# Second attention: the head groups as one written-out block with two buffers of keys and values, small work moved to ScalarE and GpSimd

### What is the reference?

```python
Q = (query @ Wq.T).reshape(B, QL, HEADS, HEAD_DIM)
K = kv_k.reshape(KV, HEADS, HEAD_DIM)
V = kv_v.reshape(KV, HEADS, HEAD_DIM)
scores = jnp.einsum('bqhd,khd->bhqk', Q, K) * SCALE
attn = jax.nn.softmax(scores, axis=-1)
out = jnp.einsum('bhqk,khd->bqhd', attn, V).reshape(B, QL, HIDDEN)
return out @ Wo.T
```

### Which lines change?

The four groups become one block in which all 16 batches are written out. Keys and values have two buffers each, and the next group is loaded straight into the one that is not in use, so the copies `kst[1]` to `kst[0]` and `vnext` to `vcur` and the clearing between groups are gone. The maxima of a batch end three key tiles before its end, not two, `maxp` is doubled, and the first two units of the following batch's maxima stand ahead of `turn_max` in the plan. ScalarE now copies the sums to `osb`, makes the first part of the split maxima and the copy `mres`, and copies the turned sums to SBUF; VectorE keeps one subtraction and the reciprocal, and GpSimd multiplies. The first product of maxima (batch 0) reads `kst[0]`. The last batch's turned sums stay with VectorE.

```diff
-            vnext = sb("vnext", [P, NKT, HG * DH], F32, l1)
-            vcur = sb("vcur", [P, NKT, HG, VC], F32, l1)
+            vcur = [sb(f"vcur{i}", [P, NKT, HG, VC], F32, l1) for i in range(2)]
+            aT = vcur[NG % 2][:].rearrange("p t h c -> p (t h c)")[:, 0:KD * S].rearrange("p (k s) -> p k s", k=KD)
...
+            turned = xn[:, 0:S // D, :].rearrange("p t d -> p (t d)")
             orec = sb("orec", [P, TB, HG], F32, l1)
-            maxp = sb("maxp", [P, 2, NP, TB, KEYS // 512], F32, l1)
+            maxp = sb("maxp", [P, 2, 2, NP, TB, KEYS // 512], F32, l1)
...
+            AHEAD = 3
+            BATCHES = NG * NB
+
+
+            def schedule():
+
+                plan = [[] for _ in range(BATCHES * NKT)]
+                for B in range(BATCHES - 1):
+                    begin, end = B * NKT - (AHEAD if B else 0), (B + 1) * NKT - AHEAD
+                    for u in range(NU):
+                        plan[begin + u * (end - begin) // NU].append(("max", B + 1, u))
+                for B in range(BATCHES - 1):
+                    plan[(B + 1) * NKT - AHEAD].append(("turn_max", B + 1, 0))
+                    plan[(B + 1) * NKT + 2].append(("turn_out", B, 0))
+                for b, kts in enumerate(FRONTS):
+                    for n, kt in enumerate(kts):
+                        plan[(BATCHES - 1) * NKT + kt].append(("front", b, n))
                  return plan
...
+            plan = schedule()
+            tail = ("turn_out", BATCHES - 1, 0)
+            flat = [e for ev in plan for e in ev] + [tail]
+
+
+            by_act = [e[0] in ("turn_max", "turn_out") and e is not tail for e in flat]
+            nth_taken = [by_act[:n + 1].count(by_act[n]) for n in range(len(flat))]
+
+            stage_in, score_mm, exp_done, value_mm, sums_taken, unit_mm, unit_taken, unit_act, mrow_act, outs_ready, out_done, late_in = \
+                group_sems = sems("stage_in score_mm exp_done value_mm sums_taken unit_mm unit_taken unit_act mrow_act outs_ready "
+                                  "out_done late_in")
+
+            def wait_unit(eng, n):
+
+                eng.wait_ge(unit_act if by_act[n] else unit_taken, nth_taken[n])
...
-            def run_scores(g, last):
...
-                        if not last:
-                            sp.wait_ge(keys_moved, PIECES)
-                            load_keys(sp, 1, g + 1, stage_in)
-                            sp.wait_ge(values_moved, PIECES)
-                            load_values(sp, g + 1)
...
+            with nc.Block() as block:
+                @block.sync
+                def _(sp):
+                    load_queries(sp, NB - 1, 0)
+                    for B in range(BATCHES):
+                        g, i = divmod(B, NB)
+                        if i == 0:
+                            if g:
+                                sp.wait_ge(score_mm, NKT * HG * B)
+                                load_queries(sp, NB - 1, g)
+                            if g + 1 < NG:
+                                load_keys(sp, (g + 1) % 2, g + 1, stage_in)
+                            else:
...
+                        if g + 1 < NG:
+                            if g and i == 0:
+                                sp.wait_ge(value_mm, NKT * B)
+                            load_values(sp, g + 1, i)
+                        if B + 1 < BATCHES:
+                            sp.wait_ge(rows_ready, B + 2)
+                            load_maxima(sp, (B + 1) % NB)
+                            sp.wait_ge(rows_in, 16 * 2 * QP * (B + 2))
+                        if g + 1 < NG and i < NB - 1:
+                            sp.wait_ge(score_mm, NKT * HG * (B + 1))
+                            load_queries(sp, i, g + 1)
+                    for b in range(NB - 1):
+                        store_rows(sp, b, NB)
+                        sp.wait_ge(rows1_out, 16 * (b + 1))
+                    sp.wait_ge(late_in, 16 * (4 * KD + 2))
+                def _(pool):
+                    for B in range(BATCHES - 1):
+                        pool.wait_ge(outs_ready, B + 1)
+                        g, i = divmod(B, NB)
+                        nc.gpsimd.tensor_tensor(out_rows(g, i), turned.rearrange("p (t h c) -> p t h c", t=TB, h=HG)[:, :, :, 0:DH],
+                                                orec[:].unsqueeze(3).to_broadcast([P, TB, HG, DH]), ALU.mult).then_inc(out_done, 1)
+                    for b in range(NB - 1):
+                        norm_pool(pool, NB + b, main)
...
                 def _(pe):
...
+                    for G in range(BATCHES * NKT):
+                        B, kt = divmod(G, NKT)
+                        if B and kt == 0:
+                            pe.wait_ge(rows_in, 16 * 2 * QP * (B + 1))
+                        one, two = halves(G)
+                        scores(B, kt, 0)
+                        for e in one:
+                            unit(*e)
+                        scores(B, kt, 1)
+                        if G:
+                            values(G - 1, 0)
+                        scores(B, kt, 2)
+                        for e in two:
+                            unit(*e)
+                        scores(B, kt, 3)
+                        if G:
+                            values(G - 1, 1)
+                    values(BATCHES * NKT - 1, 0)
+                    values(BATCHES * NKT - 1, 1)
+                    unit(*tail)
+
...
+                def _(act):
+                    units = 0
+
+                    def take_units(events):
+                        nonlocal units
+                        for kind, i, u in events:
                             base = 3 + 2 * (units % 2)
+                            if kind == "turn_max":
+                                act.wait_ge(unit_mm, units + 1)
+                                act.wait_ge(rows_in, 16 * 2 * QP * i)
+                                nc.scalar.copy(mrow[:, 0, :], ps[0:HG * TB, base, 0:P]).then_inc(mrow_act, 1)
+                                nc.scalar.copy(mres[:], ps[0:HG * TB, base, 0:P]).then_inc(unit_act, 1)
+                            elif kind == "turn_out":
+                                act.wait_ge(unit_mm, units + 1)
+                                if i:
+                                    act.wait_ge(out_done, i)
+                                nc.scalar.copy(turned, ps[:, base, :]).then_inc(unit_act, 1)
                             units += 1
 
+                    for G in range(BATCHES * NKT):
+                        B, kt = divmod(G, NKT)
+                        if B and kt == 1:
+                            act.wait_ge(value_mm, NKT * B)
+                            nc.scalar.copy(osb[:], ps[:, 7, :]).then_inc(sums_taken, 1)
+                        for j in range(HG):
+                            n = G * HG + j
                             act.wait_ge(score_mm, n + 1)
+                            if G >= 2 and j == 0:
                                 act.wait_ge(value_mm, G - 1)
                             nc.scalar.activation(pring[:, n % (2 * HG), :], ps[:, n % 3, :], ACT.Exp,
                                                  scale=float(DH) ** -0.5).then_inc(exp_done, 1)
+                            if j % 2:
+                                take_units(halves(G)[j // 2])
+                    act.wait_ge(value_mm, NKT * BATCHES)
+                    nc.scalar.copy(osb[:], ps[:, 7, :]).then_inc(sums_taken, 1)
...
                 def _(dve):
+                    ch = Chain(dve, steps[0])
+                    units = 0
+
+                    def unit(kind, i, u):
+                        nonlocal units
+                        base = 3 + 2 * (units % 2)
+                        if not by_act[units]:
                             dve.wait_ge(unit_mm, units + 1)
+                        if kind == "max":
+                            max_reduce(u, i, base).then_inc(unit_taken, 1)
+                            if u == NU - 1:
+                                wait_unit(dve, units)
+                                max_total(i).then_inc(max_done, 1)
+                        elif kind == "front":
+                            front_results(i, u, base)
+                        elif kind == "turn_out" and i == BATCHES - 1:
+                            view = ps[:, base, :].rearrange("p (t h c) -> p t h c", t=TB, h=HG)
+                            dve.wait_ge(out_done, BATCHES - 1)
+                            ch(nc.vector.reciprocal(orec[:], view[:, :, :, DH]))
+                            ch.wait()
+                            dst = out_rows(NG - 1, NB - 1)
+                            for t in range(TB):
+                                w = nc.vector.tensor_tensor(dst[:, t], view[:, t, :, 0:DH],
+                                                            orec[:, t, :].unsqueeze(2).to_broadcast([P, HG, DH]), ALU.mult)
+                            w.then_inc(unit_taken, 1)
+                        units += 1
+
+                    def rest_of_maxima(B):
+
```

(132 more changed lines are left out.)

298 lines of the change are left out of this document (76 added, 222 removed).

### What did one profiled run look like?

The page is one execution under the profiler, slowest core; times in us unless marked ns, Lnnn a source line. Parts: engine busy times, 40 slices in busy tenths (PEclk is TensorE's granted clock), DMA queues, the critical chain, the costliest instruction groups (busy, mean ns, idle before and its releaser), DMA issues. The chain is left out here.

```text
span 2347.1 us, 40536 instructions
## 1 busy us (share of the span) xinstructions
PE 2068.1 (88%) x15956; PEld 1023.0 (44%) x15956; DVE 1624.3 (69%) x2073; ACT 1354.0 (58%) x2639; POOL 260.1 (11%) x273
## 2 busy tenths in 40 slices
PE   6793999972669999989999979999989999999885
PEld 3553899961223333323333323333323333446653
DVE  3336122225889999979999979999979998214434
ACT  1220444420118888868888858888858888563221
POOL 0001344421110000000000000000000000002462
PEclk9895999995659999989999979999979999879997
DMA  4202778856224000023000032000020000001124
GB/s 133 85 11 77 225 233 259 248 179 103 80 43 55 8 8 2 8 36 46 8 8 1 9 49 33 8 8 2 8 76 1 2 2 2 19 10 34 52 81 151
DMA packets 100705, 141.08 MB, mean 60 GB/s; under 512 B 26162, under 2 KB 73246, under 8 KB 99742
## 3 DMA queue, kind: packets, MB, share of 16 engines
q1 hardware_dynamic: 91102, 112.72, 18.5%
q0 software_dynamic: 9408, 25.70, 3.5%
HBM read 106.40 MB, written 31.72 MB: 59 GB/s over the span
## 5 line engine op out<-in xcount | busy, mean ns | idle before, releaser
L1399 ACT ACTIVATE pring<-banks 128x512 f32<-128x512 f32 x2048 | 1117.5, 595 | 334.3 <-PE banks L1303 226.2
L1001 DVE TENSOR_REDUCE maxp<-banks 128x2 f32<-128x1024 f32 x1024 | 1240.6, 1224 | 59.3 <-PE banks L995 54.9
L1303 PE MATMUL banks<-qst,kst 50*128 50x512 f32 x2048 | 782.1, 464 | 25.6 <-DVE kst L1408 25.6
L995 PE MATMUL banks<-kst,qst 48*128 48x512 f32 x2048 | 743.2, 472 | 40.2 <-DVE maxp L1001 38.0
L1316 PE MATMUL banks<-pring,vcur 128*17 128x256 f32 x8192 | 661.1, 396 | 10.7 <-DVE osb L1477 8.7
L1303 PEld LDWEIGHTS banks<-qst,kst 50*128 50x128 f32 x2048 | 318.3, 191 | 482.3 <-ACT pring L1399 405.7
L995 PEld LDWEIGHTS banks<-kst,qst 48*128 48x128 f32 x2048 | 294.4, 193 | 86.3 <-DVE maxp L1001 78.2
L1316 PEld LDWEIGHTS banks<-pring,vcur 128*17 128x17 f32 x8192 | 137.4, 96 | 389.6 <-issue 215.5
L766 ACT ACTIVATE hT<-banks,b 128x128 f32<-128x128 f32 x295 | 108.2, 368 | 186.8 <-PE banks L703 171.2
L904 DVE TENSOR_SCALAR yo<-banks,wblock 128x256 f32<-128x256 f32 x59 | 28.5, 484 | 224.1 <-PE banks L712 224.1
L703 PE MATMUL banks<-xgT,w1r 128*128 128x128 f32 x1180 | 144.5, 278 | 1.8 <-issue 1.0
(11 more groups left out here) (301 smaller groups left out, 1329.7 us busy)
## 6 DMA issues: line engine op xcount, KB each, us to landing
w1r<-in_L_ffn_w SPq DMA_DIRECT2D x59, 640.0 KB
kst<-key_parts SPq DMA_DIRECT2D x24, 512.0 KB, 18.1
key_parts<-ksp SPq DMA_DIRECT2D x32, 256.0 KB
w2all<-in_L_ffn_w SPq DMA_DIRECT2D x12, 640.0 KB, 7.5
w2all<-expert_rows SPq DMA_DIRECT2D x12, 512.0 KB, 8.5
qst<-query_parts SPq DMA_DIRECT2D x96, 64.0 KB, 2.2
normed_rows<-xn SPq DMA_DIRECT2D x8, 512.0 KB, 2.9
kf<-in_kT SPq DMA_DIRECT2D x16, 256.0 KB
```

Of the source, the lines that this page charges most:

```text
L995: mm = nc.tensor.matmul(ps[:, base + r, :], qst[i][rows, hp, qt * P:(qt + 1) * P], keys[rows, hp, kb * 512:(kb + 1) * 512], start=True, st ...
L1001: return nc.vector.tensor_reduce(maxp[:, :, hp, qt, kb], ps[:, base:base + 2, :], X, ALU.max)
L1303: nc.tensor.matmul(ps[:, n % 3, :], kst[0][rows, j // 2, kt * P:(kt + 1) * P], qst[i][rows, j // 2, :], start=True, stop=True).then_inc(sc ...
L1399: nc.scalar.activation(pring[:, n % (2 * HG), :], ps[:, n % 3, :], ACT.Exp, scale=float(DH) ** -0.5).then_inc(exp_done, 1)
```

### How fast was the old version?

| | |
|---|---|
| profiled execution | 2348.85 us, span 2347.1 us |
| mean granted TensorE clock | 0.913 |
| TensorE matmul busy | 2068.1 us (88%) |
| VectorE busy | 1624.3 us (69%) |
| ScalarE busy | 1354.0 us (58%) |
| GpSimd busy | 260.1 us (11%) |
| VectorE reductions of the scores (L1001), 1024 | 1240.6 us, 1224 ns each |
| exponentials on ScalarE (L1399), 2048 | 1117.5 us, 595 ns each |

### What happened to the run time?

Faster: a run takes 3.3% less time than it did.

The changed kernel took 2272.09 us (median of 10 runs, 2268.74 to 2284.26) against 2352.63 us of the kernel before (10 runs, 2334.37 to 2370.12). The ratio is 0.9673, 95% interval 0.9646 to 0.9701: 3.3% or about 77 us faster (the two medians lie 80.5 us apart). The profiled execution took 2274.59 us, its span is 2272.9 us, the mean granted clock 0.932.

A forecast was written before the change was run, and what follows sets the result against it. VectorE was taken as the bound between first and last negated maximum: 15 x 79.5 plus 6 us gives 1198.5, 102 less than 1300.2. With the last batch unchanged, 2359 - 102 = 2257 us, range 2232 to 2284.

The forecast's parts named there:

- A seam between two groups costs more than a batch, and the change removes the excess: Across group boundaries: three intervals of 97.7 us against 83.05 for other batches; without copy, drained engines and restart, 79.5 each.
- The restart at half clock: At each group boundary: TensorE restarts at half clock, part of the 97.7 us interval; the change takes it away.
- The first block starts without the copy: First interval, with the block's start and the copy of keys: 93.6 us before; afterwards 79.5 plus 6 for the start.
- VectorE is the bound inside a group, so each inner batch falls from 83.05 to 79.5 us when the small work leaves it: Batches inside a group: VectorE keeps 78.4 us of work plus 1.1 of waits, 79.5 us in place of 83.05.
- The pace of the reductions: VectorE in each batch: reductions run end to end at 1.212 us each, so 64 take 77.6 us.
- The waits: VectorE in each batch: 1.1 us added for waiting on ScalarE at the two hand-overs.
- The batch before: Kernel before, eight intervals not across a boundary: 957.5 - 3 x 97.7 = 664.4 us, or 83.05 each.
- ScalarE takes the added copies within its slack: ScalarE in each batch: some 2.5 us more work, fitting its 13 of 88 us free.
- The last batch, limited by TensorE, stays: After the last negated maximum: 137 us at mean clock 0.77, unchanged, though its clock may fall otherwise.
- The strongest way to the other side: Each batch: TensorE waits on ScalarE's copies, starving VectorE 4 us; last batch +30, leaving 2347 us; slower had chance 0.01.

### Why was the prediction right in its direction and range, and its gain too large?

The prediction was 2257 us, 102 us less than before; the kernel took 2272, and the ratio makes it 77 us less. The main cause of the gain is the end of the seams between the four groups of heads: with one written-out block and two buffers, but all small work left on VectorE, the kernel already ran at 0.9716 of the time before, against 0.9673 for the whole change. In the traces the seams are 50.3 of the 65.2 us saved between the first and the last maxima.

That the time fell inside the predicted range, 2232 to 2284 us, is in part luck. All 102 us were foretold between the first and the last maxima, and the traces show 65.2 there. The kernel before took 2352.6 us over ten runs, not 2359, and 2352.6 - 65.2 would be 2287, outside the range. The rest came from outside that stretch; in the traces it is a last batch 11 us shorter, which was foretold to stay.

- **A seam between two groups costs more than a batch, and the change removes the excess: right.** Foretold were three seams of 97.7 us, 14.7 more than the 83.05 taken for a batch, falling to the length of an inner batch. They were 99.4 us on average, 17.0 more than a batch of 82.43, and became 82.6. The step also named the parts, a copy, empty engines and a restart at a low clock. With the copy of the keys alone taken away a seam fell to 91.9 us, so the copy is 7.5 us and the rest 9.3. Writing the loop out alone left seams of 98 to 102 us.
- **The restart at half clock: right.** In the kernel before TensorE's granted clock is 0.50 (of its two levels the lower, 1.2 GHz) from 1039 to 1052 us. TensorE had waited 6.72 us for the copied keys:

```profile
1040.46 0.79 PE L1303 MATMUL banks<-qst,kst 50*128 50x512 f32 x1 [6.72 <-DVE kst L1408]
```

  In the kernel after it is 1.00 over the same seam. The first row is of the kernel before, the second of the kernel after; the columns are the stretch, its length, busy us (instructions) of TensorE's matmuls, its weight loads, VectorE, ScalarE and GpSimd, then the granted clock, the DMA share and GB/s:

```profile
1039.00:1052.00 13.00, 9.07 (x46) 3.64 (x46) 10.72 (x10) 5.21 (x10) 0.00 (x0) 0.50 0.74 109
```

```profile
1027.00:1040.00 13.00, 12.89 (x120) 4.68 (x112) 10.92 (x11) 10.61 (x21) 0.62 (x1) 1.00 1.02 126
```

  The Trainium skill, page "TensorE: Matmul & The Clock Gate", Part 1, says that the default state is throttled and activity releases the throttle. At this seam the trace agrees, with 0.50 behind the gap and 1.00 where there is none.
- **The first block starts without the copy: right.** 8 us were foretold, and the first interval fell from 95.4 to 87.0.
- **VectorE is the bound inside a group, so each inner batch falls from 83.05 to 79.5 us when the small work leaves it: this step failed.** An inner batch measured 82.43 us before and 81.74 after, 0.7 in place of 3.55 us; over eleven batches 6.5 us and not 39. It is TensorE that has no time left. One inner batch of the kernel before, of the kernel after, and of the changed kernel with its turned tiles sent through the score banks:

```profile
860.76:943.18 82.42, 80.78 (x773) 28.86 (x773) 80.44 (x74) 69.81 (x129) 0.00 (x0) 1.00 0.02 6
```

```profile
852.16:933.91 81.75, 81.27 (x773) 29.03 (x773) 78.61 (x68) 70.96 (x133) 0.62 (x1) 1.00 0.07 10
```

```profile
852.26:932.84 80.58, 80.29 (x777) 28.68 (x773) 78.70 (x67) 70.94 (x133) 0.62 (x1) 1.00 0.07 10
```

  The change took VectorE's busy time from 80.44 to 78.61 us, and VectorE's idle time rose from 1.98 to 3.14. TensorE was idle for only 1.64 us of the batch before and for 0.48 after. The 79.5 us went wrong in these terms:
  - The pace of the reductions. The prediction took 1.212 us each, 77.6 for 64, as VectorE's own. In the kernel after, away from the small work, 50 reductions take 61.34 us, 1.23 each, with TensorE busy throughout. Where products lie ready, as at the start of a group in the kernel before, four take 4.61 us, the last of them 1.23, so they start 1.13 us apart:

```profile
790.78 61.34 DVE L1003 TENSOR_REDUCE maxp<-banks 128x2 f32<-128x1024 f32 x50
```

```profile
1043.72 4.61 DVE L1001 TENSOR_REDUCE maxp<-banks 128x2 f32<-128x1024 f32 x4
```

    So VectorE could go faster and TensorE's products set the pace (read from the rows; no run tests it), and the 1.212 was a mean over both kinds. 64 x 1.227 is 78.5 us, 0.9 more than foretold.
  - The waits. 1.1 us were foretold for the two hand-overs to ScalarE, and those two measured 0.79 + 0.36. A third was not foretold: 1.68 us behind the four transposes of the sums, `turn_out`, which take the place of a pair of maxima in TensorE's order and in its banks. With the small work back on VectorE an inner batch was 82.20 us: 1.80 us of work more, 1.42 us of waiting less. With the turned tiles sent through the score banks, products and copies the same, VectorE's waits fell from 2.83 to 1.56 us and the batch to 80.58; TensorE's busy time fell by 0.98 of these 1.2 us. So the place of the turned tiles cost 1.2 us, and whether by the bank or by the order is open. Pace and waits are 2.6 us, of which the reductions that start 1.13 us apart behind a wait make some good: 81.74 is 2.2 more than 79.5.
  - The batch before. 83.05 was a remainder, with all three seams taken to be as long as the first, 97.7; the other two were 100.72 and 99.71, and what they had more was spread over the inner batches, 0.6 us each.
- **ScalarE takes the added copies within its slack: right.** They are 0.24 + 0.25 + 0.59 + 0.58 = 1.66 us per batch, where 2.5 were foretold; ScalarE is busy 71.0 of 81.75 us. VectorE's wait near the copy of the sums is 0.36 us, and it was 0.34 when VectorE made that copy.
- **The last batch, limited by TensorE, stays: open.** It took 131 us before and 120 after. Its length goes with the granted clock: with the small work put back on VectorE 132 us at 0.78; with the turned tiles through the score banks 119 at 0.87; with the groups written out only 120 at 0.86; with the key copy gone too 118 at 0.88. So both lengths occur with and without the change, and a single pair of profiles cannot tell whether the 11 us are its doing. Five of the six enter the batch alike, with TensorE waiting 0.74 us for the negated maxima (not the one with the turned tiles in the score banks). In the kernel before the granted clock was then 0.51 over 28 us, in the kernel after 1.00:

```profile
1983.55 0.27 PE L1362 MATMUL banks<-ident,mneg 128*16 128x128 f32 x1 [0.74 <-DVE mneg L1005]
1984.00:2012.00 28.00, 28.00 (x131) 10.50 (x130) 4.26 (x12) 11.88 (x21) 0.00 (x0) 0.51 0.00 1
```

```profile
1918.82 0.27 PE L1376 MATMUL banks<-ident,mneg 128*16 128x128 f32 x1 [0.74 <-DVE mneg L1012]
1919.00:1946.00 27.00, 27.00 (x213) 11.74 (x212) 6.15 (x19) 19.36 (x38) 1.63 (x2) 1.00 0.01 2
```

  The other long one, 132 us, starts with the same 28 us at 0.51. Before the change TensorE has this wait at each of 14 further ends of a batch, 10.4 us in all; with the first two units of maxima placed ahead of `turn_max` it is gone there. Whether fewer such waits also mean fewer falls of the clock, and so a part of the 77 us, is not shown.
- **The strongest way to the other side, ScalarE's copies starving VectorE by 4 us in each batch:** it did not come; the waits it meant are 0.79 + 0.36 us.

What stays open: why the kernel before with its loop written out was 0.35% slower than with the loop; why the clock falls behind some of the 0.74 us waits and not behind others; what the new order of the maxima is worth alone (with all small work on VectorE an inner batch is 82.20 us in place of 82.43); and how the 77 us of the ten runs divide, since only one execution of each kernel has a trace.

### What carries over to other kernels?

Before work is moved off the engine that seems to bound a stage, look at where in time it stands, and at how much idle time the next engine has: if the rows beside the work show its engine about to wait, the work fills a hole, and moving it leaves the hole (1.80 us moved, 1.42 us of new idle time, here). An engine whose instructions follow each other without a gap need not be the bound: look whether the engine that feeds it is ever idle. The seam between two blocks is worth more than its longest instruction: the copy was 4.64 us, the seam 17, because work that runs ahead stops, the engines drain and the clock starts low. And a period is read from neighbouring starts of one line, not from a remainder after the odd intervals have been set equal.

### What was not expected of the hardware?

The same last batch, limited by TensorE, took 118 to 132 us in six profiles, with mean granted clocks of 0.88 to 0.77. The two long ones had a granted clock of 0.51 over their first 28 us, with TensorE busy 28.00 of 28.00 us and only 0.74 us idle ahead of it. Shorter falls of 7 to 14 us stood inside four other intervals, in the traces of three experiments, and made each 2 to 5 us longer. The 14 us between the shortest and the longest last batch are more than three times the 3.8 us that the move of the small work gave. Values loaded head by head into a layout of 17 columns for each head raised the packets under 512 B from 26162 to 75506 and the hardware queue's share from 18.5% to 21.1%, with no wait of TensorE for them.
